# A routed mixture of experts: rows gathered two tiles ahead, results added straight to the output

**Trace summary.** The page is one execution under the profiler, slowest core; times in us unless marked ns, Lnnn a source line. Parts: engine busy times, 40 slices in busy tenths (PEclk is TensorE's granted clock), DMA queues, the critical chain, the costliest instruction groups (busy, mean ns, idle before and its releaser), DMA issues.

```text
span 2811.0 us, 57497 instructions; the slowest of 8 cores (2759.8 to 2811.0 us)
## 1 busy us (share of the span) xinstructions
PE 2313.0 (82%) x22232; PEld 1369.9 (49%) x22232; DVE 725.2 (26%) x1483; ACT 1402.1 (50%) x1454; POOL 343.7 (12%) x392
## 2 busy tenths in 40 slices
PE   5799989959899988999889977869599677997910
PEld 3555555534345543455434633547467455775700
DVE  6433222303221132212222034112122122222233
ACT  4566555669799998999989931001011000110100
POOL 2100000010110002000020101012112111221021
PEclk9899999979999999999999989889899888998965
DMA  9487999383433634334342527655915938127177
GB/s 240 131 158 147 161 161 164 106 242 144 157 113 97 183 118 148 116 106 143 132 146 103 155 52 181 167 128 134 197 53 108 180 89 153 61 62 153 38 247 246
DMA packets 121059, 394.90 MB, mean 140 GB/s; under 512 B 45008, under 2 KB 54240, under 8 KB 103392
## 3 DMA queue, kind: packets, MB, share of 16 engines
q0 software_dynamic: 69872, 138.50, 29.0%
q1 hardware_dynamic: 50928, 252.73, 26.4%
HBM read 635.36 MB, written 127.53 MB: 271 GB/s over the span
## 4 chain that ended last, share of the span: by engine, by line
PE 65%; DMA 16%; ACT 7%; DVE 5%; issue 4%; another core or an unknown queue 1%; SPq 0%; POOL 0%; DVEq 0%; ACTq 0%; POOLq 0%
PE psO L727 10%; PE psS L821 10%; PE psP L793 9%; DMA xg<-xs,xidx 8%; PE psO L893 8%; ACT PT L950 6%; PE psS L870 6%; PE psS L876 5%; PE psP L800 4%; PE psP L688 4%; PE psP L684 4%; DMA out<-acc 3%; PE psP L680 2%; DMA QTp<-qd 2%; DMA swg<-swgub 1%
## 5 line engine op out<-in xcount | busy, mean ns | idle before, releaser
L950 ACT ACTIVATE PT<-psS,consts 128x1024 bf16<-128x1024 f32 x1024 | 1198.3, 1209 | 295.1 <-PE psS L821 243.7
L821 PE MATMUL psS<-QTp,KTp 64*128 64x512 bf16 x2048 | 407.8, 394 | 75.7 <-ACT PT L950 45.7
L967 ACT ACTIVATE egs<-psS 128x256 bf16<-128x256 f32 x253 | 94.7, 383 | 729.2 <-PE psS L870 724.0
L727 PE MATMUL psO<-Vp,PT 128*128 128x65 bf16 x8192 | 437.4, 197 | 25.6 <-DVE orow L1051 17.2
L727 PEld LDWEIGHTS psO<-Vp,PT 128*128 128x128 bf16 x8192 | 312.6, 99 | 266.4 <-issue 266.4
L793 PE MATMUL psP<-xn2T,swg 128*128 128x512 bf16 x1408 | 392.0, 394 | 33.0 <-DMA swg<-swgub 20.4
L821 PEld LDWEIGHTS psS<-QTp,KTp 64*128 64x128 bf16 x2048 | 101.2, 93 | 391.1 <-issue 376.1
L870 PE MATMUL psS<-xeT,egu 128*128 128x256 bf16 x2024 | 263.8, 274 | 14.6 <-ACT egs L967 13.5
L876 PE MATMUL psS<-xeT,egu 128*128 128x256 bf16 x2024 | 263.2, 273 | 0.0
L893 PE MATMUL psO<-edn,eprod 128*128 128x512 bf16 x1012 | 229.8, 388 | 2.5 <-DVE eprod L1287 1.0
L870 PEld LDWEIGHTS psS<-xeT,egu 128*128 128x128 bf16 x2024 | 197.1, 98 | 48.2 <-issue 20.3
(11 more groups left out here) (155 smaller groups left out, 1395.0 us busy)
## 6 DMA issues: line engine op xcount, KB each, us to landing
swg<-swgub SPq DMA_DIRECT2D x88, 512.0 KB, 4.6
xs<-zero SPq DMA_DIRECT2D x16, 2048.0 KB, 19.6
Vp<-vd SPq DMA_DIRECT2D x24, 1040.0 KB, 8.1
KTp<-kd SPq DMA_DIRECT2D x24, 1024.0 KB, 6.1
yd<-yst SPq DMA_DIRECT2D x46, 512.0 KB, 2.6
swd<-swdnb SPq DMA_DIRECT2D x16, 1408.0 KB, 7.4
xst<-xf SPq DMA_DIRECT2D x8, 2048.0 KB, 14.7
swgub<-swgu POOLq DMA_DIRECT2D x22, 512.0 KB, 36.9
```

What stands on the lines that cost most here:

```text
L727: ins = e.matmul(psO[:, 512 * h + 65 * qb:512 * h + 65 * qb + 65], PT[:, u % 4, 512 * h + 128 * qb:512 * h + 128 * qb + 128], Vp[n % 2][:, ...
L821: ins = e.matmul(psS[u % 2][:, 512 * h:512 * h + 512], KTp[b][rows, kt * 128:(kt + 1) * 128], QTp[b][rows, qsl], start=True, stop=True, ti ...
L950: e.activation(PT[:, u % 4, :], psS[u % 2][:], AF.Exp, bias=C_M12, scale=C_EIGHTH).then_inc(ex, 1)
L967: e.activation(egs[:, j % 2, :], psGU[(2 * j) % 4][:, 0:TS], AF.Silu).then_inc(g_silu, 1)
```

**Timings so far.**

- median of 3 runs: 2813.97 us (2809.27 to 3032.16)
- profiled execution: 2812.57 us, span of the slowest core 2811.0 us
- spans of the 8 cores: 2759.8 to 2811.0 us
- PE busy: 2313.0 us (82%)
- ACT / DVE / POOL busy: 1402.1 / 725.2 / 343.7 us
- bytes moved by DMA: 394.90 MB

**Computes.**

```python
x = x + attention(layernorm(x))          # 16 heads of 64, circulant projections
h = layernorm(x)                         # D = 1024
topk_w, topk_i = top_k(softmax(h @ gate_w.T), 2)     # 8 experts
topk_w = topk_w / topk_w.sum(-1) * 2.5
g = silu(h @ w_gate[e]) * (h @ w_up[e])              # F = 1408
y = sum over the two experts of topk_w * (g @ w_down[e])
out = x + y + (silu(h @ sw_gate) * (h @ sw_up)) @ sw_down    # shared, 2816 wide
```

**Patch.** The list row grows by 32 elements: the token's weight for each expert, in three bf16 parts that sum to it, and the token's number in two parts. `xg` has 8 buffers in place of 3, and the rows of tile i+2 are asked for ahead of the weights of tile i. The weights of the second tile are asked for earlier. The eviction of a result multiplies it by the row's weight, and an indirect transfer adds the rows to `out`; rows that only fill up a tile get an index beyond the output and are skipped. The additions of a tile wait for those of the tile before. `accd`, `yd` and the stage after the last tile are gone: residual and shared expert are stored in `out` itself. `x1c` moves to the end of the memory.

```diff
+NXG = 8
...
+DW = D + 32
...
-    accd = nc.dram_tensor("accd", [NCH, 4, 128, D], F32, kind="Internal").ap()
-    xs = nc.dram_tensor("xs", [E * OWN, D], BF16, kind="Internal").ap()
-    yd = nc.dram_tensor("yd", [NT * TS, D], F32, kind="Internal").ap()
+    xs = nc.dram_tensor("xs", [E * OWN, DW], BF16, kind="Internal").ap()
...
+                e.wait_ge(w_ok, 2 * cc + 2)
...
-                        e.dma_start(out=accd[cc, 2 * pr:2 * pr + 2, :, 256 * q:256 * q + 256].rearrange("t p d -> p t d"),
+                        e.dma_start(out=outr[4 * cc + 2 * pr:4 * cc + 2 * pr + 2, :, 256 * q:256 * q + 256].rearrange("t p d -> p t d"),
                                     in_=sst[k % 4][:], accum_op=ALU.add).then_inc(sst_st[k % 4], 16)
...
             def load_tokens(i):
                 for s in range(NSUB):
                     m = NSUB * i + s
-                    if m >= 3:
-                        e.wait_ge(xtr, m - 2)
+                    if m >= NXG:
+                        e.wait_ge(xtr, m - NXG + 1)
+                        e.wait_ge(row_ok, m - NXG + 1)
                     e.indirect_dma_start(
-                        out=xg[m % 3][:], out_offset=None, in_=xs,
-                        in_offset=bass.IndirectOffsetOnAxis(ap=xidx[:, i, s:s + 1], axis=0)).then_inc(xg_in[m % 3], 16)
+                        out=xg[m % NXG][:], out_offset=None, in_=xs,
+                        in_offset=bass.IndirectOffsetOnAxis(ap=xidx[:, i, s:s + 1], axis=0)).then_inc(xg_in[m % NXG], 16)
+            last_token = e.to_reg(OWN - 1)
+            def add_rows(i):
+                if i == 0:
+                    e.wait_ge(acc_st, 16 * NCH)
+                    for k in range(4):
+                        e.wait_ge(sst_st[k], 16 * 2 * LAST)
+                else:
+                    for r in range(NSUB * (i - 1), NSUB * i):
+                        e.wait_ge(y_st[r % 4], 16 * (r // 4 + 1))
+                for r in range(NSUB * i, NSUB * (i + 1)):
+                    e.wait_ge(y_ev, 2 * (r + 1))
+                    e.indirect_dma_start(
+                        out=out, out_offset=bass.IndirectOffsetOnAxis(ap=oidx[:, r % NXG:r % NXG + 1], axis=0),
+                        in_=yst[r % 4][:], in_offset=None, bounds_check=last_token, oob_is_err=False,
+                        compute_op=ALU.add).then_inc(y_st[r % 4], 16)
 
             scatter(LAST)
 
@@ -497,38 +519,37 @@
             for k in range(len(DN_CUT)):
                 load_expert_dn(0, k)
 
+            load_expert_gu(1, 0)
             e.wait_ge(tab_ok, 2)
             e.wait_ge(sc_st, 16 * 8 * NCH)
-            e.wait_ge(fill, fill_value(LAST, "up", NFS - 1))
+            e.wait_ge(slot_ev, slot_value(LAST, "up", NFS - 1))
+            for i in range(4):
+                e.wait_ge(sst_st[i], 16 * 2 * LAST)
             load_tokens(0)
-            for k in range(len(DN_CUT)):
-                load_expert_dn(1, k)
+            load_tokens(1)
+            for k in range(1, len(GU_CUT)):
+                load_expert_gu(1, k)
+            load_expert_dn(1, 0)
+            e.wait_ge(fill, fill_value(LAST, "down", 2, 1))
+            load_expert_dn(1, 1)
 
             e.wait_ge(acc_st, 16 * NCH)
-            for k in range(len(GU_CUT)):
-                load_expert_gu(1, k)
-            load_tokens(1)
+            load_tokens(2)
+            load_tokens(3)
             for i in range(2, NT):
+                if 4 <= i + 2 < NT:
+                    load_tokens(i + 2)
                 for k in range(len(GU_CUT)):
                     load_expert_gu(i, k)
+                add_rows(i - 2)
                 for k in range(len(DN_CUT)):
                     load_expert_dn(i, k)
-                load_tokens(i)
-            e.wait_ge(ypos_ok, 1)
-            e.wait_ge(down, 2 * NSUB * (NT - 1))
+            add_rows(NT - 2)
+            add_rows(NT - 1)
             for i in range(4):
                 e.wait_ge(y_st[i], 16 * ((NT * NSUB + 3 - i) // 4))
-            for T in range(NTO):
-                if T >= 4:
-                    e.wait_ge(o_add, T - 3)
-                for k in range(2):
-                    e.indirect_dma_start(
-                        out=yk[T % 4][k][:], out_offset=None, in_=yd,
-                        in_offset=bass.IndirectOffsetOnAxis(ap=ypos_i[:, T, k:k + 1], axis=0)).then_inc(yk_in[T % 4][k], 16)
-            for i in range(4):
-                e.wait_ge(o_st[i], 16 * (NTO // 4))
...
-                    e.dma_start(out=accd[cc].rearrange("t p d -> p t d"), in_=x1c[:]).then_inc(acc_st, 16)
+                    e.dma_start(out=outr[4 * cc:4 * cc + 4].rearrange("t p d -> p t d"), in_=x1c[:]).then_inc(acc_st, 16)
...
-            e.dma_start(out=accd[LAST].rearrange("t p d -> p t d"), in_=x1c[:]).then_inc(acc_st, 16)
-            for m in range(NT * NSUB):
-                e.wait_ge(y_ev, 2 * (m + 1))
-                e.dma_start(out=ydr[NSUB * TILE[m // NSUB] + m % NSUB], in_=yst[m % 4][:]).then_inc(y_st[m % 4], 16)
-            def load_acc(T):
-                e.dma_start(out=acc[T % 4][:], in_=accd[T // 4, T % 4]).then_inc(acc_in[T % 4], 16)
-            e.wait_ge(down, 2 * NSUB * (NT - 1))
+            e.dma_start(out=outr[4 * LAST:4 * LAST + 4].rearrange("t p d -> p t d"), in_=x1c[:]).then_inc(acc_st, 16)
             e.wait_ge(acc_st, 16 * NCH)
-            for i in range(4):
-                e.wait_ge(sst_st[i], 16 * 2 * LAST)
-            for T in range(4):
-                load_acc(T)
-            for T in range(NTO):
-                e.wait_ge(o_add, T + 1)
-                e.dma_start(out=outr[T], in_=acc[T % 4][:]).then_inc(o_st[T % 4], 16)
-                if T + 4 < NTO:
-                    e.wait_ge(o_st[T % 4], 16 * (T // 4 + 1))
-                    load_acc(T + 4)
-            for i in range(4):
-                e.wait_ge(o_st[i], 16 * (NTO // 4))
...
-                    e.wait_ge(xg_in[m % 3], 16 * (m // 3 + 1))
+                    e.wait_ge(xg_in[m % NXG], 16 * (m // NXG + 1))
...
-                    if j == 0:
-                        e.wait_ge(acc_st, 16 * NCH)
...
+                a, b = rka[:, Ts, :], rkb[:, Ts, :]
+                for k, ap in enumerate((a, b)):
+                    step(e.tensor_tensor(ap, sel[k][:, Ts, :],
+                                         wide(wtok[k][:, Ts].rearrange("p (t o) -> p t o", o=1), a), ALU.mult))
+                if cc == 0:
+                    step(e.tensor_copy(prow[:, 0:1], pint[:]))
+                step(e.tensor_tensor(a, a, b, ALU.add))
+                for k in range(3):
+                    part = xn2r[:, :, D + E * k:D + E * k + E]
+                    step(e.tensor_copy(part, a))
+                    if k < 2:
+                        step(e.tensor_tensor(a, a, part, ALU.subtract))
+                like = xn2r[:, :, D + 24:D + 28]
+                e.tensor_copy(like, wide(tokf[:, Ts].rearrange("p (t o) -> p t o", o=1), like)).then_inc(w_ok, 1)
+                e.tensor_copy(xn2r[:, :, D + 28:DW],
+                              wide(prow[:, 0:1].rearrange("p (t o) -> p t o", o=1), like)).then_inc(w_ok, 1)
...
+                step(e.tensor_tensor(again[:], tidx[:], ti[1][:], ALU.is_gt))
...
+                step(e.scalar_tensor_tensor(ti[3][:], again[:], float(OWN), ti[3][:], ALU.mult, ALU.add))
...
+                    step(e.tensor_tensor(padf[:, :, s], tis[:, :, s], ti[4][:], ALU.is_gt))
...
+                step(e.tensor_scalar(padf[:], padf[:], float(OWN), None, ALU.mult))
...
+                    x = xg[m % NXG]
+                    parts = x[:, D:D + 24].rearrange("p (k e) -> p k e", e=E)
+                    step(e.tensor_tensor(wrow8[:].rearrange("p (k e) -> p k e", e=E), parts,
+                                         wide(onehot[:, i:i + 1, :], parts), ALU.mult))
+                    step(e.reduce_sum(wrow[:, m % 4:m % 4 + 1], wrow8[:], axis=AX.X))
+                    e.scalar_tensor_tensor(oidx[:, m % NXG:m % NXG + 1], x[:, D + 24:D + 25], padf[:, i, s:s + 1],
+                                           x[:, D + 28:D + 29], ALU.add, ALU.add).then_inc(row_ok, 1)
             token_columns(0)
             for i in range(NT):
                 b = i % 2
@@ -1295,16 +1305,8 @@
                     for half in range(2):
                         n = 2 * r + half
                         e.wait_ge(down, n + 1)
-                        e.tensor_copy(yst[r % 4][:, half * 512:(half + 1) * 512], psD[n % 2]).then_inc(y_ev, 1)
-            for T in range(NTO):
-                e.wait_ge(acc_in[T % 4], 16 * (T // 4 + 1))
-                for k in range(2):
-                    e.wait_ge(yk_in[T % 4][k], 16 * (T // 4 + 1))
-                step(e.scalar_tensor_tensor(acc[T % 4][:], yk[T % 4][0][:], wtok[0][:, T:T + 1], acc[T % 4][:],
-                                            ALU.mult, ALU.add))
-                e.scalar_tensor_tensor(acc[T % 4][:], yk[T % 4][1][:], wtok[1][:, T:T + 1], acc[T % 4][:],
-                                       ALU.mult, ALU.add).then_inc(o_add, 1)
```

(51 more changed lines are left out.)

**After the run.** Change in run time: -6.5%.

| | before | changed |
|---|---|---|
| median | 2811.62 us | 2647.91 us (2609.46 to 2852.01) |
| profiled execution | 2812.57 us | 2652.59 us |
| span of the slowest core | 2811.0 us (core 3) | 2651.0 us (core 1) |
| span of core 5 | 2793.6 us | 2561.3 us |
| bytes moved by DMA | 394.90 MB | 364.37 MB |

The ratio is 0.9351, with a 95% interval of 0.9202 to 0.9500: 6.5% faster. In some executions of either kernel the cores of a die run longer at a lower granted clock (3032 us before, 2852 us changed); the ratio leaves these out, and the profiled one of the changed kernel too, whose cores 0 to 3 ran slower than 4 to 7. Core 3 was the slowest before and core 1 is the slowest now; both are given beside it.

The account below looks back on a forecast made before the run. TensorE was taken to stall for rows at expert changes, then stop while vector engine and DMA finish alone. Sum: 2814 - 105 (end) - 65 (expert changes) - 25 (start) + 15 (costs) = 2634 us; 2575 to 2705 in 8 of 10 cases.

Parts of the forecast that it names:

- four sizes: Forecast terms: end about 105 us gained, expert changes 65 us back, start of expert stage about 25 us back, costs about 15.
- The end stage: After the last tile: 128 us of only loading, gathering, adding and storing removed; two unhidden additions remain; gain about 105 us.
- tail: At the kernel's end: two last row transfers with addition, hidden by nothing, estimated at 15 to 25 us.
- The expert changes: In the tiles: TensorE stands six times for rows queued behind weights, 107.5 us in all; 65 us expected back.
- where two changes follow each other the stall moves to the weights: Consecutive expert changes: weights still take some 33 us and more, additions queued ahead of down weights about 15 us per tile.
- The costs: Three small vector instructions per row block ahead of the evictions, and row weights in the routing: about 15 us in all.
- The start: Start of expert stage: 32.7 us wait for rows behind second expert's weights; about 25 us back, some lost to later shared weights.
- The way to the slower side: In the tiles: scattered additions over 35 us each hold up weights and eviction buffers; about 2860 us; slower given 0.04.

Follow-up runs that it names:

- second series: The changed kernel itself, unedited, run once more on another chip beside its own runs of before: 2617.47 us median, ratio to before 0.9312.

**Why the prediction was right.**

The forecast was 2634 us, 2575 to 2705; measured were 2648 us, and 2617 us in a second series (ratios 0.9351 and 0.9312). The mechanism was right: both long stretches without work went as argued. Its four sizes were all off, the first by a tenth and the others by more, and that the sum came out so near is in part luck, as told below under the core that sets the time.

**Main cause.** Two things that no work covered before have gone, of like size: TensorE's waits for token rows that stood behind expert weights in a queue (114.9 us in core 5's tiles), and a stage of transfers and additions after the last tile (132 us there, 14 us now). The order of loads alone, on the kernel before, took it from 2815 to 2706 us (ratio 0.9635). The changed kernel with its rows put back behind the weights, which keeps the new end, came to 0.9632. Together 0.0365 + 0.0368 = 0.0733 would be saved if they added up; measured were 0.065 and 0.069, which agrees within the intervals.

**The end stage.** I put its removal at 105 us: 128 us less an exposed tail of two additions, 15 to 25 us. From the last down product on, core 5 needed 132 us before and 14 us changed, core 3 129 and 14: 115 to 117 us gained. The step that was mis-sized is the tail: the kernel ended 13 us after the last eviction, with one 512 KB addition issued before it and one behind it, so the two did not add up as I had let them.

**The expert changes.** I expected 65 us back of 107.5, less 15 us of new vector work: 50 us. The tile stage fell from 797 to 687 us on core 5 and from 797 to 703 us on core 3. On core 5 every wait for rows went (114.9 us), and just 17.6 us of wait for weights came. The mis-sized step is "where two changes follow each other the stall moves to the weights", which kept 42 of the 107.5 us back in my sum. It does happen, but just once on core 5, and it cost 16.6 us: the down products there are 47.5 us apart. At the other changes on core 5 they stayed 29.9 us apart, through stretches in which the DMA share was 1.00, where they had been up to 56.5 us apart before. On no core do the waits for down weights in the tiles add up to more than 22.4 us. I read it so that the down product of the tile before and the products of the tile itself, together 30 us, cover what the queue still has to bring; no run tests this reading. With the rows put back behind the weights the tile stage was 801 us on core 3 and the waits for rows 111.2 us, with the 8 row buffers in place: it is the order in the queue.

A second gain was not in my sum. TensorE's granted clock was 0.50, its 1.2 GHz level, in the last microseconds of such a wait and in the transposes behind it, and the down product that followed took 10.9 us where it takes 9.7 at 2.4 GHz. In the tile stage the mean rose from 0.93 to 0.99, and TensorE's busy time fell by 12 us on core 5; with 97 us of waits less, this makes the 110 us. By the Trainium skill, *TensorE: Matmul & The Clock Gate*, Part 1, an idle TensorE falls to 1.2 GHz and its clock gate knows this state and that of 2.4 GHz and none between; the trace agrees, 0.50 behind a wait and 1.00 from 2060 to 2100 us of the changed kernel's core 5.

**The costs.** 15 us for the row instructions was too much in the tiles. On cores 4 to 7 the tile stage was 683.6 us in the mean with the order alone, 686.9 us with row weights and plain stores, 688.3 us with additions. The second series of that same changed kernel has 690.9 us, so some 5 to 7 us go to both together, and how they split can't be told. The row weights in the routing fall ahead of the end of the softmax. Over the eight cores that end is at 1616.7 us before, and at 1625.6 and 1621.2 us in the two profiles of the changed kernel; it is at 1614.7 us in the kernel that only asks for a third of the second expert's weights later and has the same routing. A cost there does not stand out of the scatter.

**The start.** Here I expected 25 us back and got 5 us on core 5 and a loss of 5 us on core 3. The wait for rows behind the second expert's weights went (51 us to 25 us on core 5), as argued. But the shared products in front of it took 226 us in place of 205: I had named that price and not counted it. With a third of those weights asked for later, the shared gate and up products ended 157 us after the softmax and not 168, and 4 us of that was lost behind them; so this third explains some 7 of the 21 us, and the rest was not taken apart. The Trainium skill, *DMA: Bandwidth & Descriptors*, "Issuing engines are not separate DMA queues", says that transfers of all issuing engines share the same 16 DMA engines; the trace agrees: loads of shared weights on SyncE's queue, 4.5 us to landing in the median, stood 19.9 and 49.2 us in core 5's chain while GpSimd's queue held expert weights, at a DMA share of 0.98 in each. Before the change the chain had one such piece there, of 47.2 us, also at 0.98.

**The core that sets the time.** My sum took core 3's waits and expected 180 us. From the start to the end core 5 gained 232 us and core 3 192 us, but the time after is that of core 1, which gained 138 us, from 2789 to 2651 us. Core 1 had 85.4 us of waits for rows to lose, and its tile stage fell by 46 us, from 778 to 732. Between the slowest core before and the slowest after lie 160 us. In the second series core 1 is the slowest again, with 714 us of tiles. So most cores gained more than my sum and the one that counts gained less; neither was forecast, and the time came out between them.

**The way to the slower side** needed over 35 us for a tile's additions, tile after tile. One addition of 512 KB landed after 7.7 us in the median on core 5, two one behind the other would be 15 us, against a tile period of 29.9 us. Single ones do reach it: the longest landed after 50.2 us, and GpSimd waited 29.0 us for it once, just ahead of the 16.6 us in which TensorE waited for down weights. With plain stores 13.2 us of that wait stayed.

**Left open.** The medians of the two series differ by 30 us. The executions that the ratios go by differ less, 2609 and 2643 us against 2603 to 2632 us, and the ratios agree within their intervals. What keeps core 1 slow is not known. In its chain in the first profile there are pieces of about 5 us, and one of 13.75 us, that no queue or engine of the profile explains, beside ScalarE's and VectorE's gate work:

```profile
2156.54 0.38 ACT egs L964
2156.92 5.34 another core or an unknown queue
```

Such pieces make up 11.1% of core 1's chain in the tiles, 2.7% of core 5's in the same execution and, in the second series, 5.0% of core 1's. What they wait for was not settled.

**What to carry to other kernels.**

A small transfer that unblocks a busy engine belongs ahead of the large ones in its queue; asking for it earlier cost five more buffers here and gave about half of the gain. A stage at the end that only moves data can be spread as additions over stages whose transfers have time left, and its price there must be taken from the landing time against the period, not from its bytes. When large loads are moved earlier, count what already runs there: of the 26 us won at the start of the tiles on core 5, 21 us were paid back on shared weights. And when the metric is the slowest of several cores, read the waits on each: the slowest before need not be the one that sets the time after.

**What the runs showed of the hardware.**

An indirect transfer that adds 512 KB of fp32 rows into memory landed after 7.7 us in the median on core 5 (2.8 to 50.2 us), while a direct addition of 256 KB took 6.6 us on core 3 and 8.8 us on core 5 in the kernel before. GpSimd was busy 1.59 us issuing it, against 0.98 to 1.06 us for a gather of rows or weights. The eviction that multiplies by a row's weight took 751 ns in place of 692 ns for the copy. A run of tiles with the DMA share at 0.99 to 1.06 left the matmuls at a granted clock of 1.00 and unchanged in duration (9.66 us for a down product).
